# Graph convolution and mixture of experts: spare output rows for rows of no token, an earlier first list, more buffers, shared fills

### What is the reference?

```python
def _slconv(x, adj, S, W):
    support = jnp.einsum('bnf,fh->bnh', x, W)
    return jnp.einsum('nm,bmh->bnh', adj * S, support)

def gnn(x, adj, W1, W2, W3):                # S = adj
    h = relu(_slconv(x, adj, adj, W1))
    h = relu(_slconv(h, adj, adj, W2))
    return _slconv(h, adj, adj, W3)

def moe(tokens, router_w, w1, b1, w2, b2):  # 8 experts, top 2
    probs = softmax(tokens @ router_w.T)
    rw, re = top_k(probs, 2)
    rw = rw / max(rw.sum(-1), 1e-12)
    out = tokens
    for e in range(8):
        out = out + combine[:, e:e+1] * (gelu(tokens @ w1[e] + b1[e]) @ w2[e] + b2[e])
    return out

x = x + gnn(layernorm(x), adj, W1, W2, W3)  # x is 64 x 128 x 128, fp32
x = x + moe(layernorm(x), ...)
```

### Which lines change?

The output in device memory gets (64 + 28) x 128 spare rows, which `kernel()` cuts off. Each block has a column of spare row numbers (`spare`); VectorE takes the smaller of a row's token number and its spare number into a new tile `block_ids`, and the indirect store uses that tile, without a bound. The buffers for rows and results go from 16 to 24. The fills are done two at a time: 14 by SyncE behind the loads of blocks 25 to 31, 14 by ScalarE behind the GELU of blocks 14 to 20. The first list's arithmetic on VectorE moves to the end of the last but one graph step, its turn on TensorE to behind the first quarter of `graph_hidden2` of the last, and its copy to ahead of `choose` there.

```diff
-    BLOCK_BUFS = 16
+    BLOCK_BUFS = 24
+    FILLS = ((0, PAIRS // 2), (PAIRS // 2, PAIRS))
+    FILLS_AT_ONCE = 2
+    FILL_BEHIND = 14
...
+        def load_ends(engine, low, high):
+
+            _, values = nc.values_load_multi_w_load_instructions(
+                ends_int[0:1, low:high], engines=[engine], min_val=0, max_val=(NOWHERE - 1) * P,
+                skip_runtime_bounds_check_because="a region's first row and at most TOKENS behind it")
             return values
...
-            def fill_ends():
-
-                sp.wait_ge(ends_known, 1)
-                for low in range(0, PAIRS, AT_ONCE):
...
+            def fill_ends(low):
+
+                for end in load_ends(mybir.EngineType.SP, low, low + FILLS_AT_ONCE):
+                    sp.dma_start(sorted_rows[bass.ds(end, P), :], empty_rows[:]).then_inc(ends_filled, DONE)
...
                 if j == EARLY:
-                    fill_ends()
...
                 load_block(j, slots_at[j - chunk_at])
+                if 0 <= j - EARLY < (FILLS[1][1] - FILLS[1][0]) // FILLS_AT_ONCE:
+                    sp.wait_ge(ends_known, 1)
+                    fill_ends(FILLS[1][0] + (j - EARLY) * FILLS_AT_ONCE)
...
+            nc.gpsimd.iota(spare_int[:], pattern=[[P, BLOCKS]], base=TOKENS, channel_multiplier=1)
...
             def store_block(j):
                 r = j % BLOCK_BUFS
+                pool.wait_ge(block_ids_done, j + 1)
                 pool.wait_ge(block_done, j + 1)
                 nc.gpsimd.indirect_dma_start(
-                    out=out, out_offset=bass.IndirectOffsetOnAxis(
-                        ap=block_rows[r][:, ID_AT:ID_AT + 1].bitcast(u32), axis=0),
-                    in_=block_out[r][:], in_offset=None, bounds_check=TOKENS - 1, oob_is_err=False,
+                    out=out, out_offset=bass.IndirectOffsetOnAxis(ap=block_ids[r][:], axis=0),
+                    in_=block_out[r][:], in_offset=None,
                 ).then_inc(block_stored[r], DONE)
...
-                dve.wait_ge(block_half, j + 1)
                 if j >= BLOCK_BUFS:
                     dve.wait_ge(block_stored[r], block_landed(j - BLOCK_BUFS))
+                nc.vector.tensor_scalar(block_ids[r][:], block_rows[r][:, ID_AT:ID_AT + 1].bitcast(u32),
+                                        spare[:, j:j + 1], None, ALU.min).then_inc(block_ids_done, 1)
+                dve.wait_ge(block_half, j + 1)
...
-                if s == GROUPS - 1:
-                    list_sums(0, 2, 4)
                 if 1 <= s:
                     add_graph(s - 1)
                 if s == GROUPS - 1:
-                    list_sums(0, 4, 5)
+                    list_out(0)
...
                 if s == GROUPS - 2:
-                    list_sums(0, 0, 2)
+                    list_sums(0, 0, 5)
+                    list_rows(0)
...
+                if 0 <= j - FILL_BEHIND < (FILLS[0][1] - FILLS[0][0]) // FILLS_AT_ONCE:
+                    act.wait_ge(ends_known, 1)
+                    low = FILLS[0][0] + (j - FILL_BEHIND) * FILLS_AT_ONCE
+                    for end in load_ends(mybir.EngineType.Activation, low, low + FILLS_AT_ONCE):
+                        act.dma_start(sorted_rows[bass.ds(end, P), :], empty_rows[:]).then_inc(ends_filled, DONE)
...
                 graph_hidden2(s, 0)
+                if s == GROUPS - 1:
+                    turn_list(0)
...
-    out = nc.dram_tensor(_OUT, (groups * nodes * per_group, features), mb.dt.float32, kind="ExternalOutput").ap()
+    tokens = groups * nodes * per_group
+    rows = tokens + (tokens // nodes + len(pairs)) * nodes
+    out = nc.dram_tensor(_OUT, (rows, features), mb.dt.float32, kind="ExternalOutput").ap()
```

More of the change, by code:

```diff
@@ L104, in gnn_moe_kernel @@
         empty_rows = sb("empty_rows", [P, ROW])
+        spare_int = sb("spare_int", [P, BLOCKS], u32)
+        spare = sb("spare", [P, BLOCKS])
         adj_sb = sb("adj_sb", [P, P])
@@ L181, in gnn_moe_kernel @@
         block_sum = sb("block_sum", [P, F])
+        block_ids = [sb(f"block_ids{i}", [P, 1], u32) for i in range(BLOCK_BUFS)]
         block_out = [sb(f"block_out{i}", [P, F]) for i in range(BLOCK_BUFS)]
@@ L286, in gnn_moe_kernel @@
         block_half = sem("block_half")
+        block_ids_done = sem("block_ids_done")
         block_done = sem("block_done")
@@ L314, in load_slots @@
                 skip_runtime_bounds_check_because="the smaller of NOWHERE and a sum that is not below zero")
+            return values
+        def load_ends(engine, low, high):
+            _, values = nc.values_load_multi_w_load_instructions(
+                ends_int[0:1, low:high], engines=[engine], min_val=0, max_val=(NOWHERE - 1) * P,
+                skip_runtime_bounds_check_because="a region's first row and at most TOKENS behind it")
             return values
@@ L435, in _ @@
             nc.gpsimd.tensor_copy(codes[:], codes_int[:])
+            nc.gpsimd.tensor_copy(spare[:], spare_int[:])
             nc.gpsimd.tensor_copy(region[:], region_int[:])
@@ L742, in _ @@
                 if s == GROUPS - 1:
-                    list_sums(0, 4, 5)
+                    list_out(0)
                 if 2 <= s:
                     choose(s - 2)
-                if s == GROUPS - 1:
-                    list_rows(0)
                 if 1 <= s:
@@ L768, in _ @@
                     find_places(s - 2)
-                if s == GROUPS - 1:
-                    list_out(0)
                 s3_low(s)
@@ L1054, in _ @@
                 graph_out(s, 1)
-                if s == GROUPS - 1:
-                    turn_list(0)
                 graph_hidden2(s, 3)
@@ L1129 @@
         args.append(nc.dram_tensor(f"in_{name}", a.shape, mb.dt.from_np(a.dtype), kind="ExternalInput").ap())
-    out = nc.dram_tensor(_OUT, (groups * nodes * per_group, features), mb.dt.float32, kind="ExternalOutput").ap()
+    tokens = groups * nodes * per_group
+    rows = tokens + (tokens // nodes + len(pairs)) * nodes
+    out = nc.dram_tensor(_OUT, (rows, features), mb.dt.float32, kind="ExternalOutput").ap()
     gnn_moe_kernel(nc, *args, out)
     result = run_bass_kernel_spmd(nc, [arrays], core_ids=[0]).results[0][_OUT]
-    return (result.reshape(groups, nodes, per_group, features).transpose(0, 2, 1, 3)
+    return (result[:tokens].reshape(groups, nodes, per_group, features).transpose(0, 2, 1, 3)
             .reshape(batches, nodes, features))
```

### Where does the old version spend its time?

One profiled execution on the slowest core, in us unless ns is written; L12 is line 12 of the kernel. 1 busy time (PEld: TensorE's weight loads), 2 busy tenths in 40 slices (PEclk: granted clock), 3 DMA queues, 4 the chain that ended last, 5 costly groups with the idle time before them and its releaser, 6 DMA issues.

```text
span 435.2 us, 9333 instructions
## 1 busy us (share of the span) xinstructions
PE 377.0 (87%) x2738; PEld 345.7 (79%) x2738; DVE 239.3 (55%) x1096; ACT 215.4 (50%) x518; POOL 245.3 (56%) x341
## 2 busy tenths in 40 slices
PE   4699999999999999999999997877803989998970
PEld 4588998998998998999899896766803989988860
DVE  2605367657756757756755674587500555555550
ACT  3245454454464554545445441545601767776650
POOL 5352147457546555654755545367770677777771
PEclk9889999999999999999999999699965999999995
DMA  6046002102201201211210111965777799888830
GB/s 202 4 141 227 2 25 74 59 16 75 75 13 62 74 27 50 74 39 38 74 50 0 51 50 46 269 183 172 206 254 225 213 278 271 255 235 231 231 77 0
DMA packets 44159, 50.57 MB, mean 116 GB/s; under 512 B 7002, under 2 KB 38684, under 8 KB 44107
## 3 DMA queue, kind: packets, MB, share of 16 engines
q1 hardware_dynamic: 38094, 37.24, 30.2%
q0 software_dynamic: 6016, 12.74, 8.2%
HBM read 33.32 MB, written 18.45 MB: 119 GB/s over the span
## 4 chain that ended last, share of the span: by engine, by line
PE 64%; SPq 15%; issue 7%; DMA 3%; DVE 3%; POOL 3%; ACT 1%; POOLq 0%; DVEq 0%
PE chain_ps L948 13%; PE pair_ps L900 8%; PE pair_ps L901 7%; PE pair_ps L902 7%; PE pair_ps L928 7%; SPq L342 5%; SPq L337 5%; PE ax_ps L909 3%; DMA block_rows<-sorted_rows 3%; SPq L355 3%; PE route_ps L969 3%; PE h_ps L918 2%; PE h_ps L998 2%; PE pair_ps L1011 2%; PE h_ps L919 2%
## 5 line engine op out<-in xcount | busy, mean ns | idle before, releaser
L492 POOL DMA_INDIRECT out_dram<-block_out,block_rows x92 | 89.7, 975 | 40.3 <-DVE block_out L721 21.9
L483 POOL DMA_INDIRECT sorted_rows<-rows,dest x64 | 62.7, 979 | 69.5 <-DVE dest L639 54.9
L837 ACT ACTIVATE h_t<-pair_ps 128x512 f32<-128x512 f32 x64 | 38.3, 598 | 88.5 <-PE pair_ps L902 88.5
L948 PE MATMUL chain_ps<-w_sb,h_t 128*128 128x128 f32 x512 | 67.8, 276 | 0.0
L948 PEld LDWEIGHTS chain_ps<-w_sb,h_t 128*128 128x128 f32 x512 | 65.2, 192 | 3.1
L716 DVE SCALAR_TENSOR_TENSOR block_sum<-pair_ps,block_rows 128x128 f32<-128x128 f32 x92 | 32.2, 350 | 62.5 <-PE pair_ps L1011 61.2
L861 ACT ACTIVATE block_hid<-h_ps,block_up 128x128 f32<-128x128 f32 x184 | 57.6, 365 | 18.1 <-PE h_ps L998 17.0
L900 PE MATMUL pair_ps<-ah_hi,w_hi 128*128 128x512 f32 x128 | 56.0, 438 | 4.0 <-DVE a_lo L545 3.3
L1011 PE MATMUL pair_ps<-down_sb,block_hid 128*128 x368 | 59.1, 284 | 0.0
L998 PE MATMUL h_ps<-block_xt,block_up 128*128 128x128 f32 x368 | 58.9, 285 | 0.0
L901 PE MATMUL pair_ps<-ah_lo,w_hi 128*128 128x512 f32 x128 | 51.7, 404 | 0.0
(11 more groups left out here) (136 smaller groups left out, 728.6 us busy)
## 6 DMA issues: line engine op xcount, KB each, us to landing
block_rows<-sorted_rows SPq DMA_DIRECT2D x92, 130.0 KB, 3.0
block_up<-in_pair_up SPq DMA_DIRECT2D x92, 129.0 KB
x_sb<-in_x SPq DMA_DIRECT2D x16, 256.0 KB, 3.0
sorted_rows<-empty_rows SPq DMA_DIRECT2D x29, 130.0 KB, 2.2
down_sb<-in_pair_down SPq DMA_DIRECT2D x1, 3584.0 KB, 12.5
out_dram<-block_out,block_rows POOLq DMA_INDIRECT x92, 2.9
sorted_rows<-rows,dest POOLq DMA_INDIRECT x64, 3.0
w_raw<-in_gnn_w SPq DMA_DIRECT2D x1, 512.0 KB, 4.5
```

Source lines behind the costliest of these rows:

```text
L483: nc.gpsimd.indirect_dma_start(out=sorted_rows, out_offset=bass.IndirectOffsetOnAxis(ap=dest[group % 2][:, b:b + 1], axis=0), in_=rows[r][ ...
L492: nc.gpsimd.indirect_dma_start(out=out, out_offset=bass.IndirectOffsetOnAxis(ap=block_rows[r][:, ID_AT:ID_AT + 1].bitcast(u32), axis=0), i ...
L837: nc.scalar.activation(h2_t[:, j, :], pair_ps[j % 2][:], ACT.Relu).then_inc(h2_ready, 1)
L948: last = nc.tensor.matmul(chain_ps[:, b * F:(b + 1) * F], h2_t[:, j, b * P:(b + 1) * P], w3_sb[:, j, :], start=(j == 0 and b == 0), stop=( ...
```

### What were the times without the change?

| what | before |
|---|---|
| time, median of 3 | 436.85 us (435.73 to 437.4) |
| profiled execution: its own time, its span | 436.93 us, 435.2 us |
| busy TensorE, VectorE, ScalarE, GpSimd | 87%, 55%, 50%, 56% of the span |
| mean granted TensorE clock | 0.944 |
| indirect stores of blocks (L492) | 92, 975 ns each, 40.3 us of idle time ahead of them |
| indirect stores that place rows (L483) | 64, 979 ns each |
| fills (L355) and the fill of the place for no block | 29 of 130 KB |

### What did the forecast say?

The prediction took the blocks' stage to be bound by GpSimd, which starts one indirect store per block at 1.28 us. Its terms were 12 + 4 - 2 = 14 us, from 436.85 to 423 us, range 416 to 430.

### Faster or slower?

The kernel now needs 2.7% less time.

The changed kernel takes 424.83 us (median of 4, 422.28 to 426.2) against 436.31 us before (median of 4, one more than in the table of before): a ratio of 0.9727, 95% interval 0.9675 to 0.9779, about 11.5 us less. The profiled execution took 425.16 us; its span is 423.4 us.

What follows compares the result with a forecast made beforehand.

Steps and rivals of the forecast that it cites:

- The gap: Blocks' stage: GpSimd's 10.78 us idle around the fills hardly recurs; stores at 1.28 us start the last at 414, 12 us less.
- The 2 us: Set against the gain: 14 fills on ScalarE hold up blocks 14 to 20; 3,584 empty rows (1.8 MB) are written.
- With 24 buffers, and fills shared out, that load is issued some 20 us sooner: Block 25's load, before only behind 28 fills on one queue, goes out some 20 us sooner; GpSimd should hardly run dry.
- The earlier begin: List known sooner: first block loads land before the last graph stage ends, VectorE's 6.7 us wait mostly goes; 4 us more.
- The bound: Indirect stores: placing stores without a bound stand 1.26 us apart, so leaving it out brings next to nothing by itself.
- The rival: Second semaphore wait before each store not hidden: 1.46 us instead of 1.28, 88 stores cost 16 us, about 439; slower 0.04.

### Why the prediction came true, and where it was off

The prediction said 423 us (416 to 430) from 436.85; the time is 424.83. The main cause is the one that it named: in the blocks' stage GpSimd starts 88 indirect stores behind its last placing store, at a fixed pace, and the end is where they begin, plus 88 paces, plus the time in which GpSimd has no block to store. Before, that was 301.42 + 88 x 1.276 + 12.0 = 425.7 us; after, 297.30 + 88 x 1.263 + 5.5 = 413.9. So 6.5 us came from GpSimd running dry for less time, 4.1 from the earlier begin, and 1.1 from the pace: 11.7 of the 11.8 us between the two profiled executions (the medians lie 11.5 apart). That the pace is GpSimd's own, and not that at which results arrive, shows in the rows: 0.30 us lie between two stores while results lie ready, at block 12 for 10 us, at block 55 for 3. Putting parts back bears the sum out: buffers and fills together cost 7.1 us, the list 3.7, the bound 0.4, 11.2 in all. The prediction's own sum was 12 + 4 - 2 = 14; that it came within 2 us of the time is in part luck, since the gap gave 3.5 us less than forecast and the pace, counted as next to nothing, gave 1.1 back.

- **The gap (predicted: 12 us go, "GpSimd should hardly run dry", less 2 for the fills on ScalarE and the spare rows).** The mechanism was right, the size wasn't: 10 us were forecast and 6.5 came. TensorE had stood 17.69 us because block 25's load waited behind 28 fills on SyncE's queue. GpSimd had stood 10.78 us for it ahead of block 23's store, since TensorE's program turns block j + 2 ahead of the last products of block j. With 16 buffers and the fills in one go put back together the kernel took 431.97 us and GpSimd's wait was 10.85 us. But GpSimd still runs dry for 5.5 us, 4.3 of it at 329 to 336 us, behind the shared fills, and 1.2 ahead of block 49's store. The 2 us were meant for ScalarE's half of the fills and the spare rows; SyncE's half, two fills between two loads, had no term in the sum.

  ScalarE's half did what was feared. A result waits for its store; that lag is GpSimd's lead. From VectorE's and GpSimd's timelines (end of a block's result to start of its store), us:

| block | 12 | 15 | 18 | 21 | 24 | 30 |
|---|---|---|---|---|---|---|
| before | 10.1 | 10.1 | 10.4 | 9.6 | 0.8 | 1.6 |
| after | 10.0 | 7.8 | 5.4 | 1.4 | 1.9 | 0.8 |

  Behind the GELU of blocks 14 to 20 ScalarE issues two fills each time, and the next block waits for it. ScalarE's timeline after, 296 to 335 us:
```profile
304.01 0.62 ACT L871 ACTIVATE block_hid<-h_ps,block_up 128x128 f32<-128x128 f32 x2
305.23 0.83 ACTq L910 DMA_DIRECT2D sorted_rows<-empty_rows  x2
306.17 0.28 ACT L863 ACTIVATE block_xt<-ax_ps 128x128 f32<-128x128 f32 x1 [1.53 <-issue]
306.34 0.62 ACT L871 ACTIVATE block_hid<-h_ps,block_up 128x128 f32<-128x128 f32 x2
```
  One block takes 2.3 us there (306.34 - 304.01), above the pace of the stores: blocks 13 to 21 took 19.9 us (results 298.72 to 318.62) where they had taken 12.0 (302.84 to 314.8), and the lead of 10 us was nearly used up. With all fills on SyncE, and none on ScalarE, the lead was still 10.4 us at block 21.

  Yet up to block 27 no store waited for a result. At an unbroken pace the stores of blocks 29 and 30 would have started at 298.56 + 25 x 1.263 = 330.1 and at 331.4 us; their results came only at 331.43 and 334.78, because TensorE could turn blocks 31 and 32 only at 329.31 and 331.61, when their rows had landed. SyncE's timeline after, 300 to 345 us, from block 25's rows (306.16) to those of block 32 (328.97):
```profile
306.16 0.33 SPq L352 DMA_DIRECT2D block_rows<-sorted_rows  x1
307.16 0.33 SPq L357 DMA_DIRECT2D block_up<-in_pair_up  x1
308.33 0.90 SPq L364 DMA_DIRECT2D sorted_rows<-empty_rows  x2
309.73 0.36 SPq L352 DMA_DIRECT2D block_rows<-sorted_rows  x1
...
325.05 0.90 SPq L364 DMA_DIRECT2D sorted_rows<-empty_rows  x2
326.12 0.35 SPq L352 DMA_DIRECT2D block_rows<-sorted_rows  x1
326.71 0.35 SPq L357 DMA_DIRECT2D block_up<-in_pair_up  x1
327.89 0.89 SPq L364 DMA_DIRECT2D sorted_rows<-empty_rows  x2
328.97 0.35 SPq L352 DMA_DIRECT2D block_rows<-sorted_rows  x1
```
  The loads of blocks 26 to 32 follow one another by 2.7 to 3.8 us, on average (328.97 - 306.16) / 7 = 3.3, against a pace of 1.263. ScalarE has a part in it too: the weights have 8 buffers, so the loads of the first weights of blocks 23 to 25 waited for the GELU of blocks 15 to 17, 1.8 us in three waits. The chain of this loss is read from the traces; how much of the 4.3 us is SyncE's and how much ScalarE's no run shows, and fills placed otherwise were not tried.

- **"With 24 buffers, and fills shared out, that load is issued some 20 us sooner."** Right: block 25's rows are loaded at 306.16 us, and before they were only at
```profile
331.35 0.35 SPq L337 DMA_DIRECT2D block_rows<-sorted_rows  x1
```
  That is 25 us sooner. The step put the two together without a price for each. With 16 buffers alone put back the kernel took 427.32 us, with the fills alone put back on one queue 427.35, with both 431.97: 2.5, 2.5 and 7.1 us, each known to some 2 us. By these medians either half alone does most of the work, since both edits put back delay the same load: fills ahead of it cost SyncE 17.3 us, and 16 buffers make the loads of blocks 24 and 25 wait until the stores of blocks 8 and 9 have landed.

- **The earlier begin (predicted 4 us).** Right: the last placing store moved by 4.1 us. The list known sooner let the first block's rows be loaded at 262.62 us instead of 268.77. With the list's old order put back the kernel took 428.5 us, 3.7 more, and the last placing store started 5.0 us later. VectorE's wait for ScalarE's rounded copy, which stood behind two block copies, went from 6.7 to 2.7 us, and to 7.0 with the old order.

- **The bound ("next to nothing by itself").** Right. The two placing stores without a bound stood 1.26 us apart before, and the stores of blocks now do too, where they had stood 1.276 apart: 0.013 us each. With the bounded store put back the kernel took 425.23 us (ratio to before 0.9714, the changed kernel's 0.9727), a difference that the times don't resolve; the last store stood 1.3 us later, and the pace was 1.276 us again. The 1.82 MB that now go to spare rows cost nothing that shows, though the DMA engines are 0.88 busy at 340 to 408 us (0.83 with the bounded store): taking these transfers away did not bring the end forward.

- **The rival (a second semaphore wait per store costs time).** It didn't come about: the idle time between two stores is 0.30 us with one wait or two. The 1.46 us a store that it was priced with came from no row.

The Trainium skill's page "Perfetto Trace Analysis" (DMA Instruction — SWDGE (GPSIMD)) says that the profiler's end of such an instruction is the end of descriptor generation, not of the data's movement. The trace agrees: a store's row lasts 0.96 us, and it lands 3.5 us (median) after its issue. Under "DMA Optimizations" the same page of the Trainium skill says that spreading transfers over the engines that can issue them may help when generation is the bottleneck. Here that, together with doing the fills two at a time between loads, was worth 2.5 us; the second engine by itself was not timed, and ScalarE's blocks waited while it issued.

### What carries over to other kernels?

Where one engine issues at a fixed pace to the end, write the time as begin + count x pace + time run dry, and look in each term for what a change does; the busy shares don't tell it. A lead between two stages is a stock: before work is moved to another queue, compare what it costs there per block with the pace of the stage behind, for every queue that gets a share, and count how long the stock lasts. Two parts that remove the same wait need not add up: undo them one at a time and both at once.

### What was unexpected of the hardware?

- A load of 64 partitions instead of 128 took SyncE longer to issue, 0.47 us against 0.33, and the full load of a block's rows between two such loads also took 0.44 against 0.33. The kernel with half of the weights' traffic from block 40 on took 433.66 us, 8.8 more than the changed kernel, with the DMA engines at 0.65 instead of 0.88. Why the issue is slower stays open.
- SyncE's feeding comes close to GpSimd's pace of 1.263 us: a block's two loads take it 1.08 us, and over blocks 45 to 85, with all that comes between, 1.25 us a block.
- A fill of 130 KB cost 17.3 / 28 = 0.62 us of issue on SyncE, the reading of its row number included, and the load behind the 28 went out only after the last of them.
